# A fused attention and aggregation kernel: where VectorE joins the row maxima in a cycle, and who adds up the row sums

**Trace summary.** The page is one execution under the profiler, slowest core; times in us unless marked ns, Lnnn a source line. Parts: engine busy times, 40 slices in busy tenths (PEclk is TensorE's granted clock), DMA queues, the critical chain, the costliest instruction groups (busy, mean ns, idle before and its releaser), DMA issues. The chain is left out here.

```text
span 3485.6 us, 97102 instructions
## 1 busy us (share of the span) xinstructions
PE 3299.9 (95%) x36608; PEld 1725.7 (50%) x36608; DVE 2917.6 (84%) x4665; ACT 2012.7 (58%) x3892; POOL 234.6 (7%) x422
## 2 busy tenths in 40 slices
PE   2799999999999999999999999999999799699999
PEld 1344444444444444444444444444444444488887
DVE  4699988888888888888888888888888566699996
ACT  3466666666666666566666656666666222355553
POOL 1122100000000000000000000000000000111110
PEclk8899999999999999999999999999999899899999
DMA  8899933333433343334334323433332333588885
GB/s 231 216 209 214 246 121 111 137 119 109 140 119 108 117 143 109 108 114 143 109 116 143 111 103 116 143 108 117 119 109 78 90 102 102 122 181 181 181 180 129
DMA packets 312489, 475.07 MB, mean 136 GB/s; under 512 B 184384, under 2 KB 225344, under 8 KB 282688
## 3 DMA queue, kind: packets, MB, share of 16 engines
q1 hardware_dynamic: 280000, 389.61, 35.2%
q0 software_dynamic: 31696, 81.81, 12.0%
q10 hardware_dynamic: 688, 2.10, 0.2%
HBM read 406.32 MB, written 67.11 MB: 136 GB/s over the span
## 5 line engine op out<-in xcount | busy, mean ns | idle before, releaser
L688 DVE CUSTOM_DVE_ANT_0 pr<-ps,mask 128x1024 f32<-128x1024 f32 x1024 | 1238.7, 1223 | 281.2 <-PE ps L370 265.2
L541 ACT ACTIVATE pr<-pr,nmax 128x1024 f32<-128x1024 f32 x1024 | 1168.6, 1142 | 21.3
L370 PE MATMUL ps<-k_st,q_st 64*32 64x512 f32 x16384 | 1138.8, 603 | 22.6 <-issue 12.4
L493 DVE STREAM_TRANSPOSE pr<-pr 128x768 f32<-128x768 f32 x1024 | 938.3, 954 | 2.2 <-ACT pr L541 2.2
L435 PE MATMUL po<-pr,v_st 128*64 128x256 f32 x6144 | 747.7, 386 | 1.5 <-issue 1.5
L535 ACT ACTIVATE nmax<-spread 128x2 f32<-128x2 f32 x512 | 88.2, 172 | 878.9 <-PE spread L389 878.9
L435 PEld LDWEIGHTS po<-pr,v_st 128*64 128x64 f32 x6144 | 407.1, 136 | 232.5 <-issue 66.0
L1100 PE MATMUL p_o<-y_hi,keep_t 128*128 128x512 f32 x1024 | 400.1, 391 | 34.7 <-ACT keep_t L1058 34.7
L1100 PE MATMUL p_o<-y_lo,keep_t 128*128 128x512 f32 x1024 | 399.8, 390 | 0.0
L411 PEld LDWEIGHTS pt<-ident,pr 128*128 128x128 f32 x2048 | 226.2, 146 | 324.1 <-issue 319.9
L411 PE MATMUL pt<-ident,pr 128*128 128x128 f32 x2048 | 334.3, 286 | 0.0
(11 more groups left out here) (78 smaller groups left out, 2137.8 us busy)
## 6 DMA issues: line engine op xcount, KB each, us to landing
mask<-mask_scr SPq DMA_DIRECT2D x224, 1024.0 KB, 5.0
weights<-in_adj POOLq DMA_DIRECT2D x128, 256.0 KB, 7.2
mask_scr<-mask SPq DMA_DIRECT2D x64, 512.0 KB, 4.8
weights<-mask_scr POOLq DMA_DIRECT2D x128, 256.0 KB, 6.2
q_st<-q_scr SPq DMA_DIRECT2D x256, 64.0 KB, 4.5
xs<-in_x SPq DMA_DIRECT2D x4, 2048.0 KB, 28.7
q_scr<-qt SPq DMA_DIRECT2D x32, 256.0 KB, 7.4
att_scr<-att_sb SPq DMA_DIRECT2D x128, 64.0 KB, 4.6
```

The costliest lines, as they stand in the source:

```text
L370: last = pe.matmul(ps[QT * r:QT * r + QT, m, half, :], q_st[dims, a, QT * j:QT * j + QT], c.k_st[e][dims, r, :], start=True, stop=True)
L493: dve.transpose(pr[a][:, 2 * w + m, 0:XW], pr[a][:, 2 * w + m, 0:XW]).then_inc(s_xt, 1)
L541: act.activation(pr[a][:, j, :], pr[a][:, j, :], ACT.Exp, bias=nmax[:, (k - 1) % 2, m:m + 1], accum_out=rsum[:, a, j:j + 1]).then_inc(s_ex ...
L688: return dve.tensor_tensor_reduce(out=out, in0=scores, in1=mask, scale=1.0, scalar=LOWEST, op0=ALU.add, op1=ALU.max, accum_out=top)
```

**Timings so far.**

| what | value |
|---|---|
| time, median of 3 | 3485.41 us |
| the profiled execution's own time; its span | 3487.33 us; 3485.6 us |
| mean granted TensorE clock | 0.983 |
| TensorE busy, 900 to 1300 us | 396.23 of 400 us |
| VectorE busy, 900 to 1300 us | 349.44 of 400 us |
| TensorE and VectorE busy, 300 to 400 us (first head) | 98.85 and 97.10 of 100 us |
| masked tile on VectorE (L688), 1,024 of them | 1238.7 us busy |
| transpose on VectorE (L493), 1,024 of them | 938.3 us busy |
| join of the maxima on VectorE (L502), 512 of them | 236 ns median |
| weight loads of the spreading (L389), 4,096 of them, 8 in a cycle | 112.6 us busy |
| GpSimd's masked copy (L634), 128 of them | 78.8 us busy |

**Task.**

```python
# x: (4096, 512), adj: (4096, 4096); 8 heads of 64
h = relu(layernorm(x))
q, k, v = heads(h) * 64 ** -0.5, heads(x2), heads(v)
scores = einsum('hnd,hmd->hnm', q, k)
scores = where(adj > 0, scores, -9e15)
x = x + einsum('hnm,hmd->hnd', softmax(scores), v)
h = relu(layernorm(x))
keep = (adj > 0) & (cumsum(adj > 0, axis=1) <= 64)
mean = (keep @ h) / max(keep.sum(1), 1)
out = x + leaky_relu(h @ W_line.T + b_line) + leaky_relu(mean @ W_nb.T + b_nb)
```

**Change tried.** VectorE's join of the maxima moves from behind the two transposes of a cycle to between them. The masked copy of GpSimd and the two products with ones are gone. Instead TensorE does eight small products once in a step (64 partitions, 32 columns of weights, 2 columns of moving data, 16 instructions), ahead of the column products and into the same PSUM bank. Behind the join VectorE adds their two halves and takes the reciprocal. The scores of the second tile of that cycle wait for this addition.

```diff
+SUM_LAG = CYCLES + 2
...
+    den = sb("den", [P, 2, RB])
...
 # TensorE, in cycle(), between the spreading and the second tile's scores
+                u, old, _, v, summed = cycle_at(p, k, SUM_LAG + 1)
+                if summed and v == 0:
+                    pe.wait_ge(s_den, old + 1)
                 if there:
                     scores(2 * n + 1, s, a, 2 * w + 1, 1, e)
                 u, s, a, w, done = cycle_at(p, k, O_LAG)
                 if done and w == 0:
                     pe.wait_ge(s_o, s + 1)
-                    pe.wait_ge(s_d, s + 1)
                     for b in range(RB):
-                        pe.matmul(po[:, a, b * P:b * P + DH], o_sb[:, a, b * P:(b + 1) * P], c.fold[:, :],
-                                  start=True, stop=True)
-                        last = pe.matmul(po[:, a, b * P + DH:b * P + DH + 1],
-                                         dsum[:, a, b * TPB:(b + 1) * TPB, :].rearrange("p j i -> p (j i)"),
-                                         c.ones[:, :], start=True, stop=True)
+                        last = pe.matmul(po[:, a, b * P:b * P + DH], o_sb[:, a, b * P:(b + 1) * P], c.fold[:, :],
+                                         start=True, stop=True)
...
 # TensorE, behind the products with V, ahead of the column products
+                _, s, a, w, summing = cycle_at(p, k, SUM_LAG)
+                if summing and w == 0:
+                    pe.wait_ge(s_exp, TILES * s + TILES)
+                    n = cycle_at(p, k, 0)[0]
+                    pe.wait_ge(s_msk, 2 * n + 2 if not isinstance(n, int) else min(2 * n + 2, TILES * STEPS))
+                    passed(pe, s_pe_passed)
+                    for j in range(TPB):
+                        for half in range(2):
+                            dims = slice(half * DH, (half + 1) * DH)
+                            last = pe.matmul(ps[QT * j:QT * j + QT, 1, half, DH:DH + RB], c.delta[dims, :],
+                                             rsum[dims, a, :].rearrange("p (b j) -> p b j", j=TPB)[:, :, j],
+                                             start=True, stop=True)
+                    last.then_inc(s_sum, 1)
...
 # VectorE, in cycle(), behind the two masked tiles
-                u, s, a, w, before = cycle_at(p, k, 1)
-                if before:
-                    for m in range(2):
+                u, _, older, v, before = cycle_at(p, k, 1)
+                for m in range(2):
+                    if before:
+                        columns = pr[older][:, 2 * v + m, 0:XW]
                         dve.wait_ge(s_exp, 2 * u + m + 1)
-                        dve.transpose(pr[a][:, 2 * w + m, 0:XW], pr[a][:, 2 * w + m, 0:XW]).then_inc(s_xt, 1)
-                u, s, a, w, done = cycle_at(p, k, O_LAG)
-                if done and w == 0:
-                    dve.wait_ge(s_fold, s + 1)
-                    dve.reciprocal(rden[:, a, :], po[:, a, 0:ROWS].rearrange("p (b n) -> p b n", n=P)[:, :, DH])\
-                        .then_inc(s_rden, 1)
-                if there:
-                    dve.wait_ge(s_col, n + 1)
-                    ge(dve, s_spread, n - 1)
-                    dve.tensor_reduce(top[0:2, k % 2, :], ps[0:2, 1, :, 0:DH].rearrange("t h (g i) -> t i h g", i=QT),
-                                      AX.XY, ALU.max, negate=True).then_inc(s_max, 1)
+                        dve.transpose(columns, columns).then_inc(s_xt, 1)
+                    if there and m == 0:
+                        dve.wait_ge(s_col, n + 1)
+                        ge(dve, s_spread, n - 1)
+                        dve.tensor_reduce(top[0:2, k % 2, :],
+                                          ps[0:2, 1, :, 0:DH].rearrange("t h (g i) -> t i h g", i=QT),
+                                          AX.XY, ALU.max, negate=True).then_inc(s_max, 1)
+                    _, s, a, w, summed = cycle_at(p, k, SUM_LAG)
+                    if m == 0 and summed and w == 0:
+                        dve.wait_ge(s_sum, s + 1)
+                        dve.tensor_reduce(den[:, a, :], ps[:, 1, :, DH:DH + RB].rearrange("p h b -> p b h"),
+                                          AX.X, ALU.add).then_inc(s_den, 1)
+                        dve.wait_ge(s_den, s + 1)
+                        ge(dve, s_att, s - 1)
+                        dve.reciprocal(rden[:, a, :], den[:, a, :]).then_inc(s_rden, 1)
...
 # ScalarE, ahead of the scaled copy of the output
+                    act.wait_ge(s_fold, s + 1)
                     act.wait_ge(s_rden, s + 1)
...
 # GpSimd
-            def sums(s, a):
-                pool.wait_ge(s_exp, TILES * s + TILES)
-                ge(pool, s_fold, s - 1)
-                passed(pool, s_pool_passed)
-                pool.tensor_tensor(dsum[:, a, :, :], c.delta[:, :].unsqueeze(1).to_broadcast([P, TILES, QT]),
-                                   rsum[:, a, :].unsqueeze(2).to_broadcast([P, TILES, QT]), ALU.mult).then_inc(s_d, 1)
```

More of the change, by code:

```diff
@@ L114, in shared_tensors @@
     c.delta = sb("delta", [P, QT], F32)
-    c.ones = sb("ones", [P, 1], F32)
     c.s_ident = sem("s_ident")
@@ L272, in _ @@
             pool.memset(c.delta[:, :], 0.0).then_inc(c.s_ident, 1)
-            pool.memset(c.ones[:, :], 1.0).then_inc(c.s_ident, 1)
             for n, (tile, width, base) in enumerate([(c.fold, DH, 0), (c.fold, DH, -DH)]
                                                     + [(c.delta, QT, -QT * r) for r in range(RANGES)]):
-                pool.wait_ge(c.s_ident, 5 + n)
+                pool.wait_ge(c.s_ident, 4 + n)
                 pool.affine_select(out=tile[:, :], in_=tile[:, :], compare_op=ALU.not_equal, fill=1.0,
@@ L326, in attention @@
     rsum = sb("rsum", [P, 2, TILES])
-    dsum = sb("dsum", [P, 2, TILES, QT])
+    den = sb("den", [P, 2, RB])
     rden = sb("rden", [P, 2, RB])
@@ L333, in attention @@
     spread = psum("spread", [P, KW])
-    s_qk, s_msk, s_col, s_max, s_spread, s_nmax, s_exp, s_xt, s_t, s_pt, s_pv, s_o, s_d, s_fold, s_rden, s_att = (
+    s_qk, s_msk, s_col, s_max, s_spread, s_nmax, s_exp, s_xt, s_t, s_pt, s_pv, s_o, s_sum, s_den, s_fold, s_rden, s_att = (
         sem(f"s_{n}") for n in ("qk", "masked", "columns", "max", "spread", "nmax", "exp", "x_turned", "t", "pt", "pv",
-                                "o", "dsum", "fold", "rden", "att"))
+                                "o", "sum", "den", "fold", "rden", "att"))
     s_top0 = sem("s_top_zero")
@@ L537, in cycle @@
                     if w == 0:
-                        ge(act, s_d, s - 1)
+                        ge(act, s_sum, s - 1)
                     for m in range(2):
@@ L656, in first_head @@
                 for k in range(count):
[L657 to L660, removed]
                     adjacency(MPP * (j - 1) + PRE_MASKS + 2 + k, PRE_MASKS + k)
[L663 to L672, removed]
+            with pool.Fori(1, SPH // 2 - 1) as j:
                 first_head(j)
             first_head(SPH // 2 - 1, NB - MPP * (SPH // 2 - 2) - PRE_MASKS - 2)
[L675 to L683, removed]
+            for h in range(1, H):
+                load_head(h, h % 2)
 def masked(dve, out, scores, mask, top):
```

**Effect.** The kernel now needs 2.7% less time.

The kernel after takes 3395.6 us, the median of 4 runs (3392.87 to 3397.0), against 3485.72 us before, the median of 4 (3484.53 to 3496.39). The ratio is 0.9733, with a 95% interval from 0.9718 to 0.9749: the change makes the kernel faster by about 90 us. The profiled execution after took 3392.87 us, its span is 3391.1 us, and its mean granted TensorE clock is 0.984 (0.983 before).

What follows compares the result with a forecast made beforehand. TensorE was taken to bound the attention phase. Join and ones, less small products and wait, were summed to 0.5 to 0.6 us a step, about 60 us over 112 steps: 3425 us, range 3397 to 3458.

Steps and rivals of the forecast that it cites:

- the early join: Attention phase, between the two tiles' scores: joining earlier saves TensorE about 0.2 us in three of four cycles, 0.55 a step.
- the price of the new row sums: TensorE, once a step: sixteen small products cost 0.3 to 0.45 us, waiting for the added halves perhaps another 0.1.
- the ones: TensorE, folding cycle: without the products with ones, half of the 0.92 us for folding and ones goes, 0.45 a step.
- GpSimd's copy: GpSimd's masked copy for the row sums: claimed to be off the path.
- The wait: TensorE, once a step: waiting for the added halves of the row sums may cost another 0.1 us.
- the first head: First 16 steps, with the conversions: the added reduction on busy VectorE takes back what the order gives, counted as 0.
- The way to a slower kernel: VectorE's chain outgrows TensorE's: 0.2 us more in each of 512 cycles, ending near 3530 us; chance of slower 0.09.

**Why the prediction was wrong, and where it was right.**

The prediction was 3425 us with a range from 3397 to 3458; measured were 3395.6 us. The time lies 1.4 us below the range, and that of the same kernel run again (3396.89) lies just below it too. The direction was right, and so was the mechanism of the early join; the price of the new row sums was not. The gain was half as large again as forecast, 90 us instead of 60.

**The main cause.** TensorE bounds the attention phase, and between the scores of a cycle's two tiles it waited for VectorE's join of the maxima, which stood behind both transposes. With the join moved alone, and the row sums left as they were, the kernel took 3411.29 us, 75 us less than before. In the step read from its trace each cycle without folding takes 4.63 us, and the one with it 5.53; before, the cycles without folding took 4.63, 4.88 and 4.78 us, and the one with it 5.73. The new row sums give the rest of the 90 us, about 15 us beside the early join.

**Right: the early join's worth.** The prediction read it from the one cycle in which VectorE was early already, and put about 0.2 us on each of three cycles, 0.55 us a step. Measured were 0.60 us in the step read from the timelines (20.02 to 19.42), 0.25, 0.15 and 0.20 in the three cycles. Reading a kernel's own best cycle as the goal for the others worked.

**Right: the ones, and GpSimd.** The products with ones were put at 0.45 us a step. The cycle with folding takes 5.53 us with them and 5.08 without: 0.45. GpSimd's copy was called off the path. In the kernel before it ended 2.26 us ahead of the products that read it, and with a copy of the same size put back into the kernel after, the time was 3398.64 us beside 3396.89 without it. Masked tiles take 1217 ns and transposes 964 ns with and without the copy, so nothing of the gain came from there. The Trainium skill, SBUF — State Buffer, section SBUF: two separate sides, says that VectorE and GpSimd share one pair of ports under an exclusive lock, which on VectorE's side concerns instructions in a two-port mode, and ones with two inputs in SBUF while GpSimd reads SBUF too. The masked tile has one input in SBUF and one in PSUM, the transpose a single input, so by that rule the copy holds up neither unless it runs in a two-port mode; the trace agrees.

**Wrong: what the new row sums cost.** The failed step is this term of the sum: 0.3 to 0.45 us a step for sixteen small products, plus another 0.1 for the wait for the added halves. Together that took away 0.4 to 0.55 us. (With 0.55 for the join and 0.45 for the ones, these terms add up to 0.45 to 0.6 us, not to the 0.5 to 0.6 that was stated.) Measured were 0.28 to 0.30 us. The products are at the lower edge of what was put on them: a step takes 18.97 us without any row sums and 19.27 with them. The wait is worth nothing: with the addition, the reciprocal and the wait left out the kernel took 3394.87 us, beside 3396.89. The addition starts on VectorE 0.2 us behind the start of the join and ends 0.45 us before the weights of the second tile's scores load. So a step gains 0.60 + 0.45 - 0.30 = 0.75 us where the prediction had 0.5 to 0.6; over 112 steps that is 84 us and not 60, which is 24 of the 30 us missed. Of the 0.2 us more in a step, 0.05 is the join and about 0.15 is this term.

**Wrong, and small: the first head.** The prediction put 0 there, because VectorE is busy for 97 of 100 us and the addition lies on it. It gained 4.4 us over 16 steps (332.1 to 327.7). The early join gives as much there alone (327.6), and without the addition and the reciprocal it was 324.8: they did take something back, 2.9 us, but not all.

**The way to a slower kernel did not happen.** It was that VectorE's own chain, with the waiting between the transposes, would become the longer one. VectorE does stand idle for 184.1 us ahead of the joins (44.1 before), 0.36 us in a cycle on the mean. In two cycles of the step read from the timeline it is 0.2, as forecast; behind the folding it is 0.69, and with the small products 0.38. But the idle time ahead of the masked tiles fell from 281.2 to 28.1 us: the wait was moved, not added, and TensorE is busy for 399.72 of 400 us.

**My second guess fell too.** After the result I read the 0.15 us by which the cycle behind the small products exceeds 4.64 as the wait for the addition. The kernel without the addition kept the 0.15. It belongs to the small products: the scores load 0.22 us behind the columns there, and 0.02 or 0.03 us in most other cycles.

**What to carry to other kernels.**

When an engine that bounds the kernel waits inside each cycle for a small operation of another engine, look where that operation stands in the other engine's order: moving it ahead of work that nobody waits for yet was worth 75 us here. If one cycle of the trace has the operation early by chance, its length is a goal for the others; here they reached it (4.63 us). Two repairs that shorten the same stretch don't add (75 and 40 us alone, 90 together), since the wait of the one can hide part of the cost of the other; price each with the other in place. And before charging a wait, follow both chains to the point where they meet: a result that is there first holds nobody up. It still takes its time on its own engine, which counts where that engine is the busier one: about 2.9 us in the first head here.

**What the runs showed of the hardware that was not expected.**

Sixteen tiny products cost more behind them than ahead. The columns that follow start 0.13 us after the first of them, but the scores load 0.22 us after the columns instead of 0.02, and of the 0.33 us by which they are late 0.28 remain at the next columns. The rows do not say what TensorE does in that gap, and no run here took it apart.

The sixteen loads of 64 x 32 weights of a tile's scores stand in 0.20 us of the timeline (1506.57), though the page of the profile gives 106 ns as the mean of one: they overlap. The Trainium skill, TensorE: Matmul & The Clock Gate, section LDWEIGHTS (loading the stationary operand), puts a load at its columns divided by 1.2 in ns, 27 ns for 32 columns. Sixteen in a row would be 0.43 us, an estimate from that page. Here one load lasts longer than that, 106 ns, and sixteen take less, 0.20 us in the scores and 0.18 us in the small products (1516.26); the measured numbers decide. The small products cost 0.28 to 0.30 us in all. The same page, section The mechanism, lets loads overlap with running products only where they go to other rows of the array, and the small products do alternate between the two halves of the rows; no run here tested whether that is the reason.
